# Expert loop: down products with the weight tile held and the activated tile streamed, sums turned back once a chunk

**Trace summary.** One profiled execution on the slowest core, in us unless ns is written; L12 is line 12 of the kernel. 1 busy time (PEld: TensorE's weight loads), 2 busy tenths in 40 slices (PEclk: granted clock), 3 DMA queues, 4 the chain that ended last, 5 costly groups with the idle time before them and its releaser, 6 DMA issues. The chain is left out here.

```text
span 1644.8 us, 31998 instructions
## 1 busy us (share of the span) xinstructions
PE 1442.6 (88%) x11861; PEld 979.1 (60%) x11918; DVE 926.4 (56%) x2531; ACT 750.9 (46%) x1991; POOL 636.2 (39%) x778
## 2 busy tenths in 40 slices
PE   5989999999987999979999967798999788649998
PEld 3545555555544666648889855566666566525555
DVE  5677777777664522222333323445656655569998
ACT  4756766777643222212222213334444443336666
POOL 2144344344323377753444434324555355500000
PEclk9999999999987999999999978998888766569999
DMA  4200110010004210111232212243324232056663
GB/s 151 84 27 21 34 33 28 21 40 14 8 8 184 77 47 18 49 47 41 86 88 67 67 35 91 82 145 97 109 78 124 76 94 75 29 197 239 247 219 131
DMA packets 120346, 135.96 MB, mean 83 GB/s; under 512 B 22216, under 2 KB 90996, under 8 KB 116096
## 3 DMA queue, kind: packets, MB, share of 16 engines
q1 hardware_dynamic: 113536, 123.31, 22.9%
q0 software_dynamic: 6656, 10.61, 2.0%
HBM read 91.73 MB, written 45.30 MB: 83 GB/s over the span
## 5 line engine op out<-in xcount | busy, mean ns | idle before, releaser
L741 PE MATMUL quad<-whhT,hT 128*128 128x384 f32 x384 | 154.8, 527 | 0.0
L891 POOL DMA_INDIRECT dispatched<-x2R,scatterR x128 | 125.0, 976 | 42.7 <-issue 41.0
L1001 DVE TENSOR_TENSOR hidden<-quad,silu 128x512 f32<-128x512 f32 x80 | 55.3, 692 | 134.7 <-ACT silu L905 134.2
L1134 POOL DMA_INDIRECT choice_out<-eout,home x80 | 80.7, 1009 | 129.3 <-DVE eout L1176 117.1
L1185 DVE TENSOR_TENSOR ehid<-quad,esilu 128x512 f32<-128x512 f32 x80 | 55.3, 692 | 126.3 <-ACT esilu L1158 126.3
L1564 POOL TENSOR_TENSOR fac<-ms,minus_half 128x32 f32<-128x32 f32 x16 | 87.4, 5460 | 93.2 <-DVE ms L1867 93.2
L905 ACT ACTIVATE silu<-quad 128x512 f32<-128x512 f32 x80 | 47.8, 598 | 162.1 <-PE quad L1044 162.0
L1158 ACT ACTIVATE esilu<-quad 128x512 f32<-128x512 f32 x80 | 47.8, 597 | 161.4 <-PE quad L1210 161.4
L2187 ACT ACTIVATE relu<-quad 128x512 bf16<-128x512 f32 x192 | 105.2, 596 | 33.2 <-PE quad L2273 18.8
L294 POOL TENSOR_SCALAR rs<-sq_sum 128x4 f32<-128x4 f32 x48 | 12.8, 268 | 249.9 <-ACT squares L389 249.9
L1033 PEld LDWEIGHTS pair_s<-shared_w,hidden 128*128 128x128 f32 x640 | 83.9, 191 | 38.7 <-issue 35.6
(11 more groups left out here) (317 smaller groups left out, 3527.2 us busy)
## 6 DMA issues: line engine op xcount, KB each, us to landing
scb<-scores_by_expert SPq DMA_DIRECT2D x32, 1024.0 KB, 6.9
choice_out<-clear SPq DMA_DIRECT2D x16, 512.0 KB, 9.1
gb<-choice_out SPq DMA_DIRECT2D x16, 512.0 KB, 3.8
dispatched<-x2TR SPq DMA_DIRECT2D x13, 400.0 KB, 4.6
xg<-dispatched SPq DMA_DIRECT2D x40, 130.0 KB, 2.2
pin<-in_ctx_dram SPq DMA_DIRECT2D x64, 64.0 KB, 2.4
xin<-in_x_dram SPq DMA_DIRECT2D x16, 256.0 KB, 2.9
xres<-in_x_dram SPq DMA_DIRECT2D x16, 256.0 KB, 2.9
```

The costliest lines, as they stand in the source:

```text
L741: nc.tensor.matmul(gates[:, j, P:4 * P], turned[:, j * P:(j + 1) * P], whhT[:], start=False, stop=False, skip_group_check=True)
L891: nc.gpsimd.indirect_dma_start(out=dispatched, out_offset=bass.IndirectOffsetOnAxis(ap=scatterR[:, k, t:t + 1], axis=0), in_=x2R[:, t, :], ...
L1134: nc.gpsimd.indirect_dma_start(out=choice_out, out_offset=bass.IndirectOffsetOnAxis(ap=home[r % GROUPS][:, t:t + 1], axis=0), in_=eout[r % ...
```

**Starting point.**

| | us |
|---|---|
| median of 3 runs (1647.93 to 1655.27) | 1651.61 |
| the profiled execution's own time | 1646.54 |
| its span | 1644.8 |

**Reference program.**

```python
h = _masked_grouped_mm(routed_in.astype(jnp.bfloat16), w_up.astype(jnp.bfloat16), onehot)
h = jnp.square(jax.nn.relu(h.astype(jnp.bfloat16)))
routed_out = _masked_grouped_mm(h.astype(jnp.bfloat16), w_down.astype(jnp.bfloat16), onehot)
...
hs = jnp.square(jax.nn.relu(xf @ shared_w_up.T))
shared_out = hs @ shared_w_down.T
...
out = combined.reshape(-1, TOP_K, dim).sum(axis=1) + shared_out
...
x = x + _L1_ffn_ref(_layernorm(x, axis=-1), ...)
```

**Modification.** In every down product the operands trade places: the weight tile (`dn_w`, `sdn`) is loaded into the array and the squared tile of 512 tokens is streamed through it, one matmul for a unit in place of four. The sum bank then holds features by tokens. ScalarE copies it to the new tile `sumT` after the relu of unit 3 of the next chunk (`COPIED`), TensorE turns it back in four transposes into `bank_t` after unit 5 (`BACK`), and VectorE adds the residual from there after the squaring of unit 6 (`OUT`, 3 before). After the last chunk the three follow one another.

```diff
--- before.py
+++ after.py
@@ -2120,8 +2120,8 @@
         LAG, BANKS = 3, 4
         relu = [sb(f"relu{k}", [P, W], BF16) for k in range(LAG)]; hid = [sb(f"hid{k}", [P, W], BF16) for k in range(LAG + 1)]
         srelu = [sb(f"srelu{k}", [P, W]) for k in range(KS)]
-        yout = two("yout", [P, CT, D])
-        names = "scaled up relu sq shared_sq down out".split()
+        yout = two("yout", [P, CT, D]); sumT = two("sumT", [P, W])
+        names = "scaled up relu sq shared_sq down copied back out".split()
         E_ = {n: sem("e_" + n) for n in names}
         e_rows = [sem(f"e_rows_loaded{k}") for k in range(3)]
         e_store = [sem(f"e_stored{b}") for b in range(2)]; e_scores = [[sem(f"e_scores_loaded{b}{h}") for h in range(2)] for b in range(2)]
@@ -2132,7 +2132,7 @@
         ORDER = list(range(KE // 2)) + [KE] + list(range(KE // 2, 3 * KE // 4)) + [KE + 1] + list(range(3 * KE // 4, KE))
 
         SPREAD = 4
-        OUT = 3
+        COPIED, BACK, OUT = 3, 5, 6
 
         def chunks_in_turn(eng, prologue, body):
 
@@ -2178,6 +2178,11 @@
 
             @block.scalar
             def _(act):
+                def sums_copied(c, b):
+                    act.wait_ge(E_["down"], c + 1)
+                    wait(act, E_["back"], c - 1)
+                    nc.scalar.activation(sumT[b][:], sum_bank[b][:], ACT.Identity).then_inc(E_["copied"], 1)
+
                 def body(i, b, more):
                     c = 2 * i + b
                     for at, k in enumerate(ORDER):
@@ -2188,8 +2193,11 @@
                         else:
                             wait(act, E_["down"], c)
                             nc.scalar.activation(srelu[k - KE][:], hid_bank[(KA * c + at) % BANKS][:], ACT.Relu).then_inc(E_["relu"], 1)
+                        if at == COPIED and c > 0:
+                            sums_copied(c - 1, 1 - b)
 
                 chunks_in_turn(act, lambda: None, body)
+                sums_copied(CHUNKS - 1, 1)
 
             @block.vector
             def _(v):
@@ -2203,9 +2211,9 @@
                                             ALU.mult).then_inc(E_["scaled"], 1)
 
                 def output(c, b, rounds):
-                    v.wait_ge(E_["down"], c + 1)
+                    v.wait_ge(E_["back"], c + 1)
                     wait(v, e_store[b], 16 * rounds)
-                    nc.vector.tensor_tensor(yout[b][:], sum_bank[b][:].rearrange("p (j d) -> p j d", d=D),
+                    nc.vector.tensor_tensor(yout[b][:], bank_t[b][:].rearrange("p (j d) -> p j d", d=D),
                                             x1R[:, bass.ds(c * CT, CT), :], ALU.add).then_inc(E_["out"], 1)
 
                 def prologue():
@@ -2238,17 +2246,21 @@
                     else:
                         pe.wait_ge(E_["shared_sq"], KS * c + k - KE + 1)
                     if at == 0:
-                        wait(pe, E_["out"], c - 1)
-                    for t in range(CT):
-                        rows = slice(t * P, (t + 1) * P)
-                        if k < KE:
-                            last = nc.tensor.matmul(sum_bank[b][:, rows], hid[(KE * c + k) % (LAG + 1)][:, rows], dn_w[:, k, :],
-                                                    start=(at == 0 and t == 0), stop=(at == KA - 1), skip_group_check=True)
-                        else:
-                            last = nc.tensor.matmul(sum_bank[b][:, rows], srelu[k - KE][:, rows], sdn[:, k - KE, :],
-                                                    start=False, stop=False, skip_group_check=True)
+                        wait(pe, E_["copied"], c - 1)
+                    if k < KE:
+                        last = nc.tensor.matmul(sum_bank[b][:], dn_w[:, k, :], hid[(KE * c + k) % (LAG + 1)][:],
+                                                start=(at == 0), stop=(at == KA - 1))
+                    else:
+                        last = nc.tensor.matmul(sum_bank[b][:], sdn[:, k - KE, :], srelu[k - KE][:], start=False, stop=False)
                     if at == KA - 1:
                         last.then_inc(E_["down"], 1)
+
+                def turned_back(c, b):
+                    pe.wait_ge(E_["copied"], c + 1)
+                    wait(pe, E_["out"], c - 1)
+                    for j in range(CT):
+                        last = nc.tensor.transpose(bank_t[b][:, j * P:(j + 1) * P], sumT[b][:, j * P:(j + 1) * P], identity[:])
+                    last.then_inc(E_["back"], 1)
 
                 def body(i, b, more):
                     c = 2 * i + b
@@ -2280,10 +2292,13 @@
                             down(c, b, at - LAG)
                         elif not (isinstance(c, int) and c == 0):
                             down(c - 1, 1 - b, KA - LAG + at)
+                        if at == BACK and c > 0:
+                            turned_back(c - 1, 1 - b)
 
                 chunks_in_turn(pe, lambda: None, body)
                 for at in range(KA - LAG, KA):
                     down(CHUNKS - 1, 1, at)
+                turned_back(CHUNKS - 1, 1)
 
 
 
```

**After the run.** Slower: a run takes 0.61% more time than it did.

| | before | after |
|---|---|---|
| median (20 runs each) | 1646.35 us | 1657.46 us |
| range | 1641.76 to 1657.16 | 1652.82 to 1664.69 |
| span of the profiled execution | 1644.8 us | 1657.5 us |

The ratio is 1.0061, 95% interval 1.0048 to 1.0075: about 10 us slower (1646.35 times 0.0061); the two medians lie 11.1 us apart. The median before, which stood at 1651.61 with three runs, is 1646.35 with twenty.

What follows compares the result with a forecast made beforehand. The prediction took VectorE, busy 58.49 of 60 us, as the bound. It summed 0.5 us a chunk over 16 chunks (8 us) and 1.3 us behind the last chunk to 9.3 us: 1661 us, between 1652 and 1669.

Steps and rivals of the forecast that it cites:

- VectorE sets the pace: Where the change acts, VectorE is busy 58.49 of 60 us; TensorE savings count only where VectorE waits, at the turn.
- The swap shortens the turn by 0.1 us a chunk: At the turn between chunks, swapping the f32 down product's operands shortens the chain VectorE waits on by 0.1 us a chunk.
- The bf16 down products gain nothing that VectorE sees: In the bf16 down products, the operand swap yields no gain visible to VectorE.
- The copy delays the relu of unit 4: In the turn, ScalarE's copy of about 0.55 us delays this relu to about 1521.9; 0.60 us returns as added time.
- VectorE filled just that place with the addition before: Behind the fourth relu, the output addition started at 1521.33 and the next squaring at 1521.93, 0.60 us later.
- The row of six squarings: At the turn, VectorE's six squarings take 2.67 us behind ScalarE's six relus, which start about 0.53 us apart.
- The transposes delay the first shared up product by 0.6 us: Outside the tail, transposes delay that TensorE product by some 0.6 us, which VectorE should just not feel.
- The tail adds 1.3 us: Behind the last chunk, copy (0.6) and transposes (less than 1.16) stand in line: about 1.3 us.
- counted the loss 16 times: Over the stage, a loss of 0.5 us a chunk gives 8 us in 16 chunks.
- The strongest way to the other side: At unit 4, faster down products ready its relu despite the copy; VectorE loses nothing, time stays about 1651 us.

**Why the prediction was right, and where a term of it was off.**

What made the kernel slower, by 10 us of 1646 (ratio 1.0061): in each turn, the stretch from the squaring of a chunk's second shared unit to the first units of the next chunk, VectorE goes at the pace of ScalarE's relus, and the residual addition stood there, partly hidden. The change put a copy on ScalarE into the turn, which holds up the squaring of unit 4 by 0.45 us, and moved the addition, which would have covered that wait, to a place where VectorE is full and pays all 0.60 us of it. A chunk went from 11.21 to 11.85 us. With only that move and a copy of the same size (from a bank that the stage does not use) made in the kernel before, and nothing else, a chunk took 11.86 us and the time rose by a ratio of 1.0051 (1.0034 to 1.0068). The other 1.3 us came behind the last chunk, where copy and transposes stand in line.

- VectorE sets the pace, and what TensorE saves is worth time only where VectorE waits for it: right. With the operands swapped alone, the turning back left out, the kernel stayed at 1.0004 (0.9986 to 1.0022), though TensorE had fewer than half the records.
- The swap shortens the turn by 0.1 us a chunk: this is the term that was off, and it was worth 0.00. I had priced the f32 down product by the shared up product, two matmuls in 1.02 us. The down product took 1.12 to 1.13 us against 1.16 before, and the next product began 0.96 us behind its start against 0.99. The rows suggest why: the up product's weight load starts 0.11 us ahead of its first matmul, while in the down product both start together, once the squared tile is there. A shared up product of the kernel before whose load started only 0.05 us ahead (1521.39 and 1521.44) took 1.08. No run moved that load by itself, so this reason is read from the rows and not tested. Of the 0.03 us won, none reached the squaring of unit 4 in the run with the swap alone: the addition ahead of it started at the same time as before.
- The bf16 down products gain nothing that VectorE sees: right, and on TensorE itself they gain almost nothing either. Four matmuls of 128 columns held it for 0.23 us from start to next start (1519.67 to 1519.90 before), one of 512 columns for 0.22 (1523.81 to 1524.03 after), both at a granted clock of 1.00, which is 2.4 GHz. The Trainium skill, "TensorE: Matmul & The Clock Gate", section "Back-to-back issue gap", gives two figures for each size. By its isolated gap, N / 2.4 + 2.5 ns, an estimate is about 0.22 us both for four short matmuls and for one long one, and the trace agrees. By its sustained figures (81 ns and 131 ns) the estimate is that a down product would have gone from 0.32 to 0.13 us, and this trace does not show that.
- The copy delays the relu of unit 4, the addition no longer fills the wait, and 0.60 us comes back as added time: right. The squaring of unit 4 starts 5.35 us into the turn in place of 5.32, without the addition in it. The measured sum is 0.64 a chunk, where 0.5 was forecast after the subtraction of the 0.1.
- VectorE filled just that place with the addition before: only in part. With the addition moved and no copy, the squaring of unit 4 started 4.90 us into the turn in place of 5.32, so the addition had cost 0.41 of its 0.60 where it stood. The copy opened the rest of the wait that would have hidden it. The row of six squarings was also misread as that of the six relus: the first two of the six belong to the last two units of the chunk before, and only four answer to relus of the turn.
- The copy and the move are not additive. The copy alone added 0.05 us a chunk (ratio 1.0002), the move alone 0.19 (1.0018), both 0.65. With the addition in place, the copy hides behind it; with the copy left out, the squarings move up by 0.41 us when the addition leaves.
- The transposes delay the first shared up product by 0.6 us, which VectorE should just not feel: right. That product starts 5.38 us into the turn (1526.57) in place of 4.83, 0.55 later, and the squaring that needs it 7.24 in place of 7.20, where the squaring of unit 4 was already 0.03 late. With no transposes, but copy and move in, the chunk was as long as in the changed kernel.
- The tail adds 1.3 us: right, 1.29. Part of that is luck: the transposes were bounded by 1.16 us and entered the sum at about 0.7 without a working.
- The forecast counted the loss 16 times, once for each chunk, but there are 15 turns: 15 times 0.5 and 1.3 are 8.8 us, not 9.3. The gain of 0.1 that did not come errs the other way; without it the sum is 15 times 0.6 and 1.3, 10.3 us. The trace shows 10.7 (9.4 in the turns, 1.3 in the tail), the ratio about 10. The forecast of 1661 us stood on a median before of 1651.61; on 1646.35 the forecast's 9.3 gives 1655.7, and 1657.46 was measured.
- The strongest way to the other side, a relu of unit 4 ready in spite of the copy, did not happen: VectorE waited 0.56 us for it.

The converse was shown too. With all of the change kept, but the copy behind unit 6, the transposes behind unit 8 and the addition back in its old place (for the chunk before the last one), a chunk took 11.21 us again and the ratio was 1.0013 (0.9997 to 1.003).

**What to carry to other kernels.**

When one engine fills a stage, look for its few idle stretches and for what stands in them. A small operation there is hidden as far as the idle time reaches (0.19 us of 0.60 here before the change, nearly all of it once a copy on another engine had widened the wait), and costs its full time once it is moved out. Added work on another engine costs nothing or nearly all of it depending on whether it delays the one relu or product that the full engine waits for next and what else that engine has to do meanwhile. So price a change by place, price two moves together, and count how often the place occurs. To price a product from a row of the trace, take a row that is like it also in what it waits for.

**What the runs showed of the hardware.**

- The copy and the relus follow one another on ScalarE without a gap (in the turn of the kernel after, start to start about 0.54 us from relu to relu, 0.47 from the copy to the next relu), so no cost of the change of function shows. The Trainium skill, "ScalarE: Activation LUTs", section "Table sets: the hidden batching unit", says that identity and relu are in every table set; the trace agrees.
- Four f32 transposes of 128x128, sent with the identity, show 0.66 us, and when they stand ahead of another product they hold it up by about 0.49 us (1526.08 to 1526.57 after).
